# Self attention staged one item further ahead, and the first loads split by need

### What does this kernel compute?

```python
# block 0: cross attention (8 heads) to the context, then a scan over 256 tokens
x = layernorm(x, g1, beta1); base_n = layernorm(base, g1, beta1)
x = residual + mha(x, base_n)
U = (layernorm(x, g2, beta2) @ W_in.T + b_in) @ Bmat
s = silu(s @ A.T) + u_t                      # for each token
...
# blocks 1 and 2: cross attention with a mask; quantised self and cross attention; feed forward
...
# block 3: self attention, 16 heads of 8, with a bias by distance
q, k, v = split(x @ qkv_w.T + qkv_b, 3)
scores = einsum('bhnd,bhmd->bhnm', q, k) / sqrt(8) + alibi_bias
x = layernorm(x + (softmax(scores) @ v) @ self_out_w.T + self_out_b)
# then cross attention, feed forward
```

### Which lines change?

In `long_attention` the splitting work (now `staged`) for item p + 2 runs in period p, while the transposes (`pack` at step 4, `pack_queries` at step 7) for item p + 1 stay in period p. Before the first period item 0 is staged whole and item 1 in part. At the start, the six loads become nine on three semaphores: what the first norms of quad 0 read (half of the context and of the input, three constants), then vectors and first weights, then the rest. The bias products move from before the first layer into its third step, and into another PSUM bank.

```diff
@@ -45,6 +45,7 @@
          ("sa_o", "sa_bv"), ("ca_o", "ca_bv"), ("ca_q", "l3_b1")]
 LATE_FOLDS = [(f"l2_f1_{t}", "l2_b3") for t in range(2 * FT)] + [(f"l3_f1_{t}", "l3_b2") for t in range(2 * FT)]
 FOLD_AT = 384
+FIRST_O = 8
 DERIVED = ["l0_k", "l0_q", "l0_v", "l0_in", "l0_o"] + [w for w, _ in FOLDS] + ["l1_x", "l1_q", "a1_x", "sa_x", "ca_x", "f3_x"]
 
 
@@ -99,7 +100,7 @@
 SLOT_PARTS = [(a, b) for a in range(2) for b in range(2)]
 C_LOADS = 5 + 2 * len(SLOT_PARTS)
 W_LOADS = 2 + 2 * len(SLOT_PARTS) + 16
-X_LOADS = 6
+FIRST_LOADS, V_LOADS, X_LOADS = 3, 2, 4
 DONE = object()
 ALL = LANES
 
@@ -138,12 +139,17 @@
 
 def long_attention(e, a, between):
 
-    def packed(l, i):
-        (e.keys, e.high, e.rest, e.mid, e.low, e.pack, nothing, e.pack_queries)[i](l)
-
-    for i in range(8):
-        packed(0, i)
+    def staged(l, i):
+        (e.keys, e.high, e.rest, e.mid, nothing, e.low)[i](l)
+
+    for i in range(6):
+        staged(0, i)
+    for i in range(3):
+        staged(1, i)
+    e.pack(0)
+    e.pack_queries(0)
     e.values(0)
+    e.mid(1)
     blocks = len(a.groups)
     for p in range(LANES + 1):
         more = p + 1 < LANES
@@ -156,8 +162,14 @@
                 e.scale(p - 2)
             if p and i == 0:
                 e.unpack(p - 1)
-            if more and i < 8:
-                packed(p + 1, i)
+            if p == 0 and i == 1:
+                e.low(1)
+            if p + 2 < LANES and i < 6:
+                staged(p + 2, i)
+            if more and i == 4:
+                e.pack(p + 1)
+            if more and i == 7:
+                e.pack_queries(p + 1)
             if p and i >= 2:
                 e.col(a, p - 1, i - 2)
             if p >= 2 and i == 5:
@@ -613,12 +627,17 @@
 
         @block.sync
         def _(sp):
-            for z in range(2):
-                sp.dma_start(CX[:, :, z * C:(z + 1) * C], ctxT).then_inc(loaded_x, 16)
-            sp.dma_start(CF[:, :], cf).then_inc(loaded_x, 16)
-            sp.dma_start(VEC[:, :], vectors).then_inc(loaded_x, 16)
-            sp.dma_start(XS[:, :, :], xT).then_inc(loaded_x, 16)
-            sp.dma_start(W[:, 0:5 * D], weights[:, 0:5 * D]).then_inc(loaded_x, 16)
+
+            early = 2 * P + 3
+            sp.dma_start(CX[:, 0:LANES, 0:C], ctxT[:, 0:LANES, :]).then_inc(loaded_first, 16)
+            sp.dma_start(CF[:, 0:early], cf[:, 0:early]).then_inc(loaded_first, 16)
+            sp.dma_start(XS[:, 0:LANES, :], xT[:, 0:LANES, :]).then_inc(loaded_first, 16)
+            sp.dma_start(VEC[:, :], vectors).then_inc(loaded_v, 16)
+            sp.dma_start(W[:, 0:5 * D], weights[:, 0:5 * D]).then_inc(loaded_v, 16)
+            sp.dma_start(CF[:, early:], cf[:, early:]).then_inc(loaded_x, 16)
+            sp.dma_start(CX[:, LANES:, 0:C], ctxT[:, LANES:, :]).then_inc(loaded_x, 16)
+            sp.dma_start(XS[:, LANES:, :], xT[:, LANES:, :]).then_inc(loaded_x, 16)
+            sp.dma_start(CX[:, :, C:2 * C], ctxT).then_inc(loaded_x, 16)
             sp.dma_start(CB[:, :].bitcast(mybir.dt.uint16), cb).then_inc(loaded_b, 16)
             sp.dma_start(NW[:, :], narrow).then_inc(loaded_b, 16)
             sp.dma_start(PROBS, probsT).then_inc(loaded_c, 16)
@@ -727,11 +746,22 @@
                 yield
                 variance(aux(0), ALL)
                 yield
-                yield
+                if quad[0] == 0:
+                    fold_first()
+                yield
+                if quad[0] == 0:
+                    pe.wait_ge(first_ready, 2)
                 pe.wait_ge(*sig["scaled"].next("pe", ALL))
                 proj(side_bank(1, "kread", ALL), w("l0_k"), BASE[:, :, 0, :], ALL)
                 context_values(side_bank(2, "vb", ALL), w("l0_v"), lambda l: BASE[:, l].rearrange("p z c -> p (z c)"))
                 yield
+
+            def fold_first():
+                pe.wait_ge(loaded_v, 16 * V_LOADS)
+                for i, (weight, bias) in enumerate(FOLDS_0):
+                    mm(aux(3)[:, i:i + 1], w(weight), vec(bias), start=True, stop=True).then_inc(first_folds, 1)
+                pe.wait_ge(first_ready, 1)
+                mm(aux(3)[:, FIRST_O:FIRST_O + 1], w("l0_o"), der("l0_v"), start=True, stop=True).then_inc(first_folds, 1)
 
             def to_l0(l):
                 dst = centered(l, None)
@@ -967,6 +997,9 @@
                 return Q[:, l], (KM_L0 if a.hd == 16 else KM)[:, l]
 
             def turn(a, l):
+                if a is A_L0 and quad[0] == l == 0:
+                    pe.wait_ge(loaded_x, 16 * X_LOADS)
+                    pe.wait_ge(loaded_b, 16 * 2)
                 pe.wait_ge(*sig["maxparts"].next("pe", l))
                 if folds[0] == len(FOLDS):
                     pe.wait_ge(x_folded, 1)
@@ -1195,13 +1228,7 @@
                        unpack, values, nothing, block_, half_den, invert, convert, spread, outs, fours, fours_end, inner, second, nothing,
                        to_l0, to_u, to_l1, to_a1, to_a2, to_f2, to_sa, to_ca, to_f3, to_end)
 
-            pe.wait_ge(loaded_x, 16 * X_LOADS)
-            for i, (weight, bias) in enumerate(FOLDS_0):
-                mm(BANK[0][:, i:i + 1], w(weight), vec(bias), start=True, stop=True).then_inc(first_folds, 1)
-            pe.wait_ge(first_ready, 1)
-            mm(BANK[1][:, 0:1], w("l0_o"), der("l0_v"), start=True, stop=True).then_inc(first_folds, 1)
-            pe.wait_ge(first_ready, 2)
-            pe.wait_ge(loaded_b, 16 * 2)
+            pe.wait_ge(loaded_first, 16 * FIRST_LOADS)
             for q in range(QUADS):
                 quad[0] = q
                 first_layer(e)
@@ -1495,8 +1522,10 @@
                        to_l0, to_u, to_l1, to_a1, to_a2, to_f2, to_sa, to_ca, to_f3, to_end)
 
             tables()
-            act.wait_ge(loaded_x, 16 * X_LOADS)
+            act.wait_ge(loaded_first, 16 * FIRST_LOADS)
             for q in range(QUADS):
+                if q:
+                    act.wait_ge(loaded_x, 16 * X_LOADS)
                 first_layer(e)
             act.wait_ge(drive, 1)
             fn(H[:, 0, :], RING[0][0:NS, 0:B], ACT.Silu).then_inc(stepped, 1)
@@ -1584,6 +1613,8 @@
                 dve.wait_ge(*sig["proj"].next("dve", ALL))
                 plus(KL, aux(1)[:, 0:S], der("l0_k"), "kread", ALL)
                 dve.wait_ge(*sig["kread"].last())
+                if quad[0] == 0:
+                    dve.wait_ge(loaded_x, 16 * X_LOADS)
                 masked_keys(KM_L0, KL, f["heads8"], 4, slice(0, LANES)).then_inc(*sig["km"].one(ALL))
                 dve.wait_ge(*sig["proj"].next("dve", ALL))
                 v.tensor_tensor(VB_WIDE.rearrange("p l (m c) -> p (l m) c", c=32), aux(2).rearrange("p (m c) -> p m c", c=32),
@@ -1876,17 +1907,18 @@
             v.memset(MP[:], 0.0)
             v.memset(U[:, 0, :], 0.0).then_inc(zeroed, 1)
             dve.wait_ge(zeroed, 1)
-            dve.wait_ge(loaded_x, 16 * X_LOADS)
+            dve.wait_ge(loaded_first, 16 * FIRST_LOADS)
+            dve.wait_ge(loaded_v, 16 * V_LOADS)
             center_outputs(WC[:, 0, :], w("l0_o"), 1, 0)
             dve.wait_ge(first_folds, len(FOLDS_0))
-            v.tensor_copy(FIRST[:, :], BANK[0][:, 0:4]).then_inc(*sig["derived"].one(ALL))
+            v.tensor_copy(FIRST[:, :], aux(3)[:, 0:4]).then_inc(*sig["derived"].one(ALL))
             dve.wait_ge(*sig["derived"].last())
             for i, (n, _) in enumerate(FOLDS_0):
                 derived(der(n), vec("l0_b" + n[3:]), FIRST[:, i:i + 1])
             dve.wait_ge(*sig["derived"].last())
             v.tensor_copy(MEANS[:, 15:16], der("l0_v")).then_inc(first_ready, 1)
             dve.wait_ge(first_folds, len(FOLDS_0) + 1)
-            v.tensor_scalar(der("l0_o"), BANK[1][:, 0:1], vec("l0_bo"), None, ALU.add).then_inc(*sig["derived"].one(ALL))
+            v.tensor_scalar(der("l0_o"), aux(3)[:, FIRST_O:FIRST_O + 1], vec("l0_bo"), None, ALU.add).then_inc(*sig["derived"].one(ALL))
             dve.wait_ge(*sig["derived"].last())
             v.tensor_copy(MEANS[:, 14:15], der("l0_o")).then_inc(first_ready, 1)
             for q in range(QUADS):
```

More of the change, by code:

```diff
@@ L355, in constants @@
     small[:, 0], small[:, 1], small[:, 2] = 1e-5, 1e-30, 1e-6
-    f32 = np.concatenate([center, mean, heads16, key_scale, heads8, ones_self.reshape(P, -1), ones_half.reshape(P, -1),
-                          ones_pair.reshape(P, -1), ones_wide, small, pick.reshape(P, -1), pick_pair.reshape(P, -1), ones_own.reshape(P, -1), sum_of], 1)
+    f32 = np.concatenate([center, mean, small, heads16, key_scale, heads8, ones_self.reshape(P, -1), ones_half.reshape(P, -1),
+                          ones_pair.reshape(P, -1), ones_wide, pick.reshape(P, -1), pick_pair.reshape(P, -1), ones_own.reshape(P, -1), sum_of], 1)
     minus = np.zeros((P, 8, P), np.float32)
@@ L386, in constants @@
     return np.ascontiguousarray(f32), np.ascontiguousarray(b16)
-F32_PARTS = dict(center=P, mean=P, heads16=8, key_scale=P, heads8=4, ones_self=128, ones_half=64,
```

(5 more changed lines are left out.)

### Where does the old version spend its time?

One profiled execution on the slowest core, in us unless ns is written; L12 is line 12 of the kernel. 1 busy time (PEld: TensorE's weight loads), 2 busy tenths in 40 slices (PEclk: granted clock), 3 DMA queues, 4 the chain that ended last, 5 costly groups with the idle time before them and its releaser, 6 DMA issues.

```text
span 1141.0 us, 18926 instructions
## 1 busy us (share of the span) xinstructions
PE 941.8 (83%) x8119; PEld 585.6 (51%) x8119; DVE 568.5 (50%) x965; ACT 578.0 (51%) x1073; POOL 38.9 (3%) x27
## 2 busy tenths in 40 slices
PE   4979999999978776688788899975776688688797
PEld 3555455554554344267565466452344257565456
DVE  2462500203477864553755525558774553755623
ACT  2333233331473777454677263364677564686363
POOL 3000000000010000003000000010000002100000
PEclk9888999998977999799999998987999799999999
DMA  8200000000000000000000000000000000000000
GB/s 230 74 0 1 1 1 1 1 1 1 1 1 1 1 1 1 1 2 1 2 2 2 1 1 19 1 1 1 1 1 1 1 1 1 1 2 2 1 1 19
DMA packets 13698, 10.91 MB, mean 10 GB/s; under 512 B 11248, under 2 KB 12528, under 8 KB 13232
## 3 DMA queue, kind: packets, MB, share of 16 engines
q1 hardware_dynamic: 13616, 9.70, 3.0%
HBM read 8.65 MB, written 1.05 MB: 9 GB/s over the span
## 4 chain that ended last, share of the span: by engine, by line
PE 59%; DVE 22%; ACT 16%; issue 2%; DMA 1%; SPq 0%; DVEq 0%; ACTq 0%
DVE MX L1775 9%; PE BANKS L1034 7%; PE BANKS L1244 6%; PE RING L1225 5%; PE RING L1176 4%; PE RING L1000 4%; DVE R L1819 3%; ACT R L1469 3%; PE RING L935 3%; ACT R L1384 2%; PE BANKS L1190 2%; ACT LV L1279 2%; ACT R L1455 2%; PE RING L717 2%; PE BANKS L710 2%; PE RING L1123 2%
## 5 line engine op out<-in xcount | busy, mean ns | idle before, releaser
L1775 DVE TENSOR_REDUCE MX<-RING 128x4 f32<-128x1024 f32 (+2 forms) x157 | 179.5, 1163 | 43.1 <-PE RING L880 29.2
L1421 ACT ACTIVATE R<-RING 128x1024 f32<-128x1024 f32 (+1 forms) x48 | 42.3, 880 | 143.2 <-PE RING L1005 143.2
L935 PE MATMUL RING<-R,Q 64*128 64x512 bf16 (+2 forms) x322 | 81.0, 563 | 32.9 <-DVE MX L1775 28.1
L1034 PE MATMUL BANKS<-R 128*32 128x256 f32 (+1 forms) x1152 | 83.9, 369 | 16.8 <-ACT R L1469 10.7
L1000 PE MATMUL RING<-Q,R 64*128 64x256 f32 (+1 forms) x556 | 86.3, 367 | 10.9 <-DVE MX L1775 4.0
L1505 ACT ACTIVATE HALVES<-RING 64x8 f32<-64x8 f32 x255 | 43.4, 170 | 101.7 <-PE RING L1225 101.7
L1244 PE MATMUL BANKS<-CB 128*128 128x512 bf16 x219 | 85.3, 390 | 0.0
L1225 PEld LDWEIGHTS RING<-HALVES,NW 64*64 64x64 f32 x510 | 47.9, 131 | 55.9 <-ACT HALVES L1505 51.2
L1455 ACT ACTIVATE R<-RING,QSC 128x1024 f32<-128x1024 f32 x43 | 47.6, 1107 | 46.1 <-PE RING L1005 46.0
L1225 PE MATMUL RING<-HALVES,NW 64*64 64x8 f32 x510 | 70.9, 210 | 0.0
L1176 PE MATMUL RING<-HN,W 128*128 128x256 f32 x256 | 60.5, 382 | 7.7 <-DVE HN L1538 5.5
(11 more groups left out here) (265 smaller groups left out, 1790.3 us busy)
## 6 DMA issues: line engine op xcount, KB each, us to landing
W<-in_weights SPq DMA_DIRECT2D x1, 1920.0 KB
XS<-in_xT SPq DMA_DIRECT2D x1, 1024.0 KB, 7.4
R<-in_maskT SPq DMA_DIRECT2D x2, 512.0 KB, 6.9
out<-XS SPq DMA_DIRECT2D x8, 128.0 KB, 2.0
CF<-in_cf SPq DMA_DIRECT2D x1, 983.5 KB, 5.6
W<-in_weights SPq DMA_DIRECT2D x1, 768.0 KB
CB<-in_cb SPq DMA_DIRECT2D x1, 712.0 KB, 8.9
CX<-in_ctxT SPq DMA_DIRECT2D x2, 256.0 KB, 3.7
```

Of the source, the lines that this page charges most:

```text
L935: last = mm(dst, q[side, t * P:(t + 1) * P], km[side, g * 512:g * 512 + n], start=True, stop=not a.mask)
L1034: last = mm(dst[32 * j:32 * j + 32, at:at + S], wt, src_of(u, t), start=not written[l, j], stop=left[l, kind, j] == 0, skip_group_check=True)
L1775: v.tensor_reduce(dst, src, AX.X, ALU.max).then_inc(*sig["rowmax"].one(l))
```

### How long did it take before?

| | before |
|---|---|
| median of 3 runs | 1142.5 us |
| the profiled execution | 1142.81 us, span 1141.0 us |
| TensorE matmul busy | 941.8 us (83%) |
| VectorE busy | 568.5 us (50%) |
| ScalarE busy | 578.0 us (51%) |
| chain that ended last: TensorE, VectorE, ScalarE | 59%, 22%, 16% |
| mean granted clock of TensorE | 0.928 of full speed |
| stretch 0 to 16.06 us: TensorE busy | 2.45 us |
| stretch 535.5 to 547 us (first item of the self attention, first quad): TensorE busy | 6.12 us of 11.5 |

### What happened to the run time?

Change in run time: -0.76%.

| | before | after |
|---|---|---|
| median | 1142.8 us (4 runs, 1139.8 to 1145.6) | 1134.1 us (4 runs, 1133.6 to 1134.7) |
| ratio | | 0.9924, 95% interval 0.9899 to 0.9950 |
| the profiled execution | 1142.81 us, span 1141.0 | 1133.6 us, span 1131.8 |
| first matmul of the first norm | 16.06 us | 6.86 us |
| first key product | 24.78 us | 16.95 us |

What follows compares the result with a forecast made beforehand. Two places on the path that sets the end: TensorE's idle start until first weights land, and its self-attention waits for VectorE's split parts. 1142.5 - 6.7 (start) - 6.3 (self attention) = 1129.5 us, range 1123 to 1137.

Steps and rivals of the forecast that it cites:

- 6.7 us from the start: Start of the kernel: earlier first norms gain 9.6 us, 2.9 are given back, 6.7 remain at the first key product.
- 6.3 from the self attention: Self attention: earlier staging removes TensorE's four waits, 9.5 us in all, for VectorE's last split part; 6.3 us gained.
- The landing of the first loads: Start: first norms begin once about 770 KB have landed instead of 2.87 MB, at 6 to 7 us, say 6.5.
- What the bias products give back: Start: bias products after the norms' matmuls hold up VectorE's scaling by 3.79 us; 2.9 of 9.6 us gained are lost.
- I count 6.3 of the 9.5 as kept: Self attention: ScalarE has more work in the first period, so only 6.3 of 9.5 us of removed waits count.
- The term that was missing: Later stages: same instructions, clock may fall differently, no time given; strongest counter-case adds lower first-layer clock, for 1146 us.

### Why the total held and its terms were off

The prediction was 1129.5 us with a range of 1123 to 1137, as the sum of 6.7 us from the start and 6.3 from the self attention. The kernel took 1134.1 us, 8.7 less than before. The direction and the range held; both terms were mis-sized, and a third was missing. In the traces the errors partly cancel: the start gave 9.1 us up to the first exponential instead of 6.7, the two self attentions together 2.9 instead of 6.3, and 2.7 were lost in between, most of it at a lower clock. That the total lies in the range owes something to luck.

**The main cause of the gain is the start.** In the trace the first norm begins at 6.86 us instead of 16.06, because it waits for about 770 KB of loads instead of 2.87 MB and no longer for the bias products (small products of weights and bias vectors). The first key product comes 7.8 us earlier and the first exponential of the first attention 9.05 us earlier, and this offset stays to the quantised attention of block 2. In all six traces with the new first loads and later products the first norm begins between 6.65 and 7.23 us. With the bias products alone put back in front, the key product came at 20.07 us instead of 16.95 and the kernel took 1137.2 us: of the 7.8 us, 4.7 are the loads' and 3.1 the products'. With the start alone changed, 16 runs in two sets were 8.5 and 8.7 us faster than before, if all are set to the same mean granted clock by the line through before's 37 runs (0.8 us for each 0.001 of clock, an estimate); with the self attention's order alone changed it was 1.9, and with both 10.4.

**The landing of the first loads (said: 6 to 7 us) was right:** 6.86.

**What the bias products give back (said: 2.9 us) was mis-sized.** The prediction held that, moved behind the first norms, they would delay the first key product by 2.9 us and leave 6.7 of the start's gain. They delayed it by 1.4: from the first norm to the key product took 10.1 us after (16.95 - 6.86) and 8.7 before (24.78 - 16.06). I had put the whole chain of products and exchanges with VectorE, 3.79 us, behind 6.94 us of norm matmuls. The products began 6.5 us after the first norm, their matmuls took 0.95 us where those of before took 1.87, and part of the chain ran while ScalarE was still at its logarithms and exponentials, for which VectorE would have waited anyway: ScalarE's exponential of the context ended at 14.4 us and VectorE scaled the context at 15.94, so the chain held it up by 1.6 us. Another 1.2 us came between the key product and the first exponential (14.75 us before, 13.5 after). In the trace with the self attention's order alone, whose start is that of before, this piece took 13.2 us, so it can come from the clock alone.

**The self attention (said: 6.3 us) failed, in the step "I count 6.3 of the 9.5 as kept".** About 2 us were kept. TensorE's four waits on the last part that VectorE splits off, 9.5 us over both quads, did vanish. But behind a wait that ended last stood others. In the first quad 4.8 us went and 5.0 came in two other places: TensorE then waited for ScalarE's 1.88 us moves of the transposed parts out of PSUM (3.1 to 6.0 us) and for VectorE's row maxima before the transposes (0.4 to 2.5 us). All waits of TensorE around that self attention add up to 20.3 us before and 19.7 after; in the second quad to 21.9 and 20.5. Its idle time over the stretch tells the same: 15.3 to 14.6 us, and 16.2 to 14.7. The length from first row maximum to last exponential stayed at 84.3 us in the first quad and fell from 85.6 to 82.7 in the second. With the self attention's order alone changed, the kernel took 1140.8 us against 1142.8, ratio 0.9975 (0.9948 to 1.0002), which by itself is not clear of noise. The staging also moved work between periods: item 2's period became 2.5 us shorter, since the last item's key and query products left it, item 1's 0.6 longer. In the first period these products now stand ahead of the second group of scores; begun one step later they let the period end 1.1 us earlier in the second quad.

Over items 0 to 2 the new order is thus 1.5 us shorter in the first quad and 2.9 in the second; in the last stretch, where nothing is staged, the first quad gave its 1.5 us back to the clock (27.7 us at a granted clock of 1.00 before, 29.2 at 0.94 after). Of the second quad's 2.9 us, 1.5 are less idle time and 1.4 are the same records run off faster, since its first period ran at 1.00 instead of 0.88. That clock repeated with the order: 0.88 in all three traces with the old order, 1.00 in all four with the new one. With the keys' transposes one step later than in the new order it was 0.88 again (14.8 us). Under the old order a wait of 3.0 us on the split part stood in that period; what made the clock fall is not shown.

**The term that was missing is the granted clock.** The prediction named it and gave it no time. Blocks 1 and 2 of the first quad lost 2.7 us in after's trace with no instruction changed there (granted clock 0.89 against 0.94 over the same 432 matmul records), and the last stretch of the first quad's self attention lost 1.5 us (0.94 against 1.00, the same 440 records). The first of these losses also came with the self attention's order alone changed, with the start of before (3.0 us). Of two traces with the start alone changed, one did not have it and the other lost 2.5 us there. So I don't charge it to either half. This is also why the halves don't add up by their medians, while they do at the same clock: the start alone took 1130.1 us in one set of runs (4) and 1138.8 in another (12), on either side of the whole change, which took 1134.1 and 1134.0. What moved the clock between executions of one kernel is not shown.

### What carries over to other kernels?

Before counting a wait as gained, look at what would end the engine's idle time next: here 4.8 us of one wait gave way to 5.0 us of two others, and only the sum of all waits over equal stretches told it. At this kernel's start nothing else ran on TensorE, so splitting the first loads by need, and moving small products that need later loads behind the first work, brought the first key product forward by 7.8 us, and the trace was still 9.4 us ahead at the quantised self attention. Where the clock moves single runs by more than the effect, put the traces side by side and compare the same instructions at the same granted clock, stretch by stretch, or set the times against the mean clocks of the runs: two medians of one kernel here lay 8.7 us apart, and at the same clock its two sets were 0.2 us apart.

### What did the runs show of the hardware?

TensorE's granted clock went between 1.00 and 0.50 (2.4 and 1.2 GHz) over the same instructions in different executions. The second quad's first layer took 21.2 us at 1.00 and 25.8 and 26.1 at 0.75 and 0.74. Over whole runs of the kernel before, a mean clock of 0.937 went with 1137.6 to 1138.3 us, 0.928 with 1141.0 to 1146.2, and 0.921 with 1150.0 to 1151.4. The Trainium skill (TensorE: Matmul & The Clock Gate, Part 1: The HAM clock gate) says of the slow clock at a kernel's start that its length varies from run to run, with the phase of a free-running activity monitor, and that this ramp costs under 1% of a typical kernel's span. The runs agree that the slow clock's cost varies between executions; they show no phase. Here it varied in the middle of the kernel too. The whole spread between executions of one kernel, from 1137.6 to 1151.4 us, is 1.2% of its time, and the times go along with the mean clock.
